# Gathering rows of x for the first eight groups while the K/V table is built, and a ring of 20

**Profile.** The page is one execution under the profiler, slowest core; times in us unless marked ns, Lnnn a source line. Parts: engine busy times, 40 slices in busy tenths (PEclk is TensorE's granted clock), DMA queues, the critical chain, the costliest instruction groups (busy, mean ns, idle before and its releaser), DMA issues.

```text
span 2138.3 us, 38997 instructions
## 1 busy us (share of the span) xinstructions
PE 1561.9 (73%) x10344; PEld 1302.1 (61%) x10345; DVE 1487.4 (70%) x3784; ACT 1335.3 (62%) x3293; POOL 1578.0 (74%) x1628
## 2 busy tenths in 40 slices
PE   7588777777677777767776777776767777777774
PEld 6467666655556666656655655665656666666664
DVE  5577777677767667667776776766776776776676
ACT  5487766656666666665665666666666666666663
POOL 1777777777777777777777777777777777777774
PEclk9698888889989888998887898888898888788787
DMA  8776555556556556555555665655655565555552
GB/s 253 225 223 187 171 160 165 161 163 169 161 160 172 163 161 165 163 166 157 168 163 155 168 168 162 166 165 163 163 165 160 162 169 161 165 165 164 162 165 79
DMA packets 281901, 358.35 MB, mean 168 GB/s; under 512 B 144624, under 2 KB 177599, under 8 KB 281682
## 3 DMA queue, kind: packets, MB, share of 16 engines
q0 software_dynamic: 77376, 211.39, 34.6%
q1 hardware_dynamic: 203730, 144.18, 24.7%
q10 hardware_dynamic: 576, 0.26, 0.0%
HBM read 339.69 MB, written 15.97 MB: 166 GB/s over the span
## 4 chain that ended last, share of the span: by engine, by line
PE 69%; issue 25%; DVE 2%; DMA 2%; ACT 1%; DVEq 0%; POOL 0%; ACTq 0%; SPq 0%; POOLq 0%
PE psW L626 25%; PE psE L606 22%; PE psT L590 10%; PE psF L598 7%; PE psQ L616 4%; DMA q_table<-q_stage 1%; PE psE L553 1%; DMA near_table<-kv 0%; POOL kv L492 0%; DVE acc L935 0%; DVEq L262 0%; DMA w_e<-in_L_gnn_WE_dram 0%; ACT kv L709 0%; DVE q_stage L849 0%; ACT hot L752 0%
## 5 line engine op out<-in xcount | busy, mean ns | idle before, releaser
L492 POOL DMA_INDIRECT kv<-kv_table,src_idx x1612 | 1574.3, 977 | 508.8 <-issue 480.4
L626 PE MATMUL psW<-msg,hot 128*128 128x136 f32 x3224 | 567.5, 329 | 527.3 <-issue 524.8
L626 PEld LDWEIGHTS psW<-msg,hot 128*128 128x128 f32 x3224 | 487.6, 225 | 573.7 <-issue 567.5
L965 DVE TENSOR_TENSOR prod<-kv,psE 128x512 f32<-128x512 f32 x403 | 276.4, 686 | 485.0 <-DMA kv<-kv_table,src_idx 300.5
L775 ACT ACTIVATE msg<-clipped 128x32 f32<-128x32 f32 x403 | 92.5, 229 | 712.9 <-DVE clipped L981 704.1
L606 PE MATMUL psE<-w_e,attrT 128*128 128x128 f32 x3224 | 516.0, 308 | 0.0
L752 ACT ACTIVATE hot<-iota,local 128x128 f32<-128x128 f32 x1612 | 508.8, 386 | 0.0
L606 PEld LDWEIGHTS psE<-w_e,attrT 128*128 128x128 f32 x3224 | 436.8, 211 | 111.7 <-issue 111.7
L757 ACT ACTIVATE hot<-hot,one 128x512 f32<-128x512 f32 x403 | 291.0, 722 | 13.1
L590 PE MATMUL psT<-ident,attr 128*128 128x128 f32 x1612 | 294.7, 315 | 4.4 <-ACT attrT L763 4.4
L1002 DVE TENSOR_TENSOR acc<-psW,acc 64x136 f32 x806 | 237.2, 294 | 87.3 <-PE psW L626 78.0
(11 more groups left out here) (103 smaller groups left out, 375.4 us busy)
## 6 DMA issues: line engine op xcount, KB each, us to landing
attr<-in_edge_attr_dram SPq DMA_DIRECT2D x403, 256.0 KB
kv<-kv_table,src_idx POOLq DMA_INDIRECT x1612, 3.1
q_near<-q_table SPq DMA_DIRECT2D x403, 32.0 KB
kv_table<-kv_stage SPq DMA_DIRECT2D x12, 512.0 KB, 3.7
q_table<-q_stage SPq DMA_DIRECT2D x12, 384.0 KB, 3.2
hot<-in_x_dram SPq DMA_DIRECT2D x12, 256.0 KB, 4.3
xT<-in_x_dram SPq DMA_DIRECT2D x8, 384.0 KB
out_dram<-xT SPq DMA_DIRECT2D x45, 64.0 KB
```

Source lines behind the costliest of these rows:

```text
L492: nc.gpsimd.indirect_dma_start(out=kv[:, g % RINGS, t, :], out_offset=None, in_=kv_table, in_offset=bass.IndirectOffsetOnAxis(ap=src_idx[: ...
L626: last = nc.tensor.matmul(psW[:, g % 2, 0:MW], hot[:, g % HOTS, t, :], msg[:, g % MSGS, t, :], start=(t == 0), stop=(t == TILES - 1))
L965: nc.vector.tensor_tensor(tiles, kv[:, u, :, 0:dim], psE[:, g % 2, :].rearrange("p (t d) -> p t d", d=dim), ALU.mult).then_inc(ke, 1)
```

**Timings so far.**

| what | value |
|---|---|
| median of 3 runs | 2137.22 us (2133.62 to 2142.01) |
| profiled execution, its own time | 2140.14 us |
| span of its profile | 2138.3 us |
| mean granted TensorE clock | 0.858 |
| GpSimd busy | 1578.0 us, 74% |
| TensorE matmul busy | 1561.9 us, 73% |
| VectorE busy | 1487.4 us, 70% |
| ScalarE busy | 1335.3 us, 62% |

**Task.**

```python
# x [6250, 128], src and dst [206250] (sorted by dst), edge_attr_128 [206250, 128], four weights [128, 128]
Qh, Kh, Vh = ((h @ W).reshape(N, 8, 16) for W in (WQ, WK, WV))
Eh = (edge_attr @ WE).reshape(-1, 8, 16)
score = einsum('ehd,ehd,ehd->eh', Kh[src], Qh[dst], Eh) / sqrt(16)
score = exp(clip(score, -5.0, 5.0))
msg = Vh[src] * score[:, :, None]
wV = segment_sum(msg, dst, num_segments=N)
Z = segment_sum(score, dst, num_segments=N)
h_out = wV / (Z[:, :, None] + 1e-06)
out = layernorm(x + h_out.reshape(N, 128))
```

**Change tried.** GpSimd gathers the rows of x (128 floats) for groups 0 to 7 into the V half of their ring slots as soon as their indices are in, and only then waits for the K/V table. While Q is projected, TensorE transposes these rows and multiplies them by the K and V weights, and ScalarE and VectorE copy the results into the same ring slots. The ring has 20 slots; the staging tiles of the K/V table now lie in slots 9 to 12 of it, and the scratch tiles for the destination features in slots 13 to 19. The destinations are put in tile order once, by VectorE, where before each reader did it. The mask for the repeated edges is made by GpSimd ahead of its gathers, and VectorE applies it with a maximum. The stores of the Q table go ahead of the places and features in SyncE's queue.

```diff
-RINGS = 16
+RINGS = 20
+EARLY_GROUPS = 8
+PROJECT_AT = (0, 1, 3, 4, 6, 7, 9, 10)
...
+    CHX = CH + EARLY_GROUPS
+
+    def products_of(c):
+
+        return 2 * c - (c >= CH)
+
+    def odd_copies(c):
+
+        return c - (c >= CH)
...
-        kv_stage = sb("kv_stage", [P, KV_STAGES, CW, 2 * dim])
...
+        early_xT = sb("early_xT", [P, 2, GROUP])
...
-        local_rows = rows[:, 0:GC * GROUP].rearrange("p (c e) -> p c e", c=GC)
...
-        spare = kv[:, RINGS - 5:RINGS, :, :].rearrange("p s t d -> p (s t d)")
+        repeated = msg[:, 0, :, :].rearrange("p t m -> p (t m)")[:, 0:GROUP]
+        SPARE = 7
+        kv_stage = kv[:, RINGS - SPARE - KV_STAGES:RINGS - SPARE, :, :]
+        assert EARLY_GROUPS <= RINGS - SPARE - KV_STAGES
+        spare = kv[:, RINGS - SPARE:RINGS, :, :].rearrange("p s t d -> p (s t d)")
         square = spare[:, 0:GC * GROUP].rearrange("p (c e) -> p c e", c=GC)
-        feat_rows = spare[:, GC * GROUP:GC * GROUP * 5 // 2].bitcast(BF16).rearrange("p (c f e) -> p c f e", c=GC, f=3)
...
-                first, n = b * TURN, min(TURN, G - 1 - b * TURN)
+                first, n = max(b * TURN, 2), min(TURN, G - 1 - b * TURN) - (2 if b == 0 else 0)
...
+            load_x(0)
+            sp.dma_start(src_idx[:, 0:2, :], src[0:2 * GROUP].rearrange("(u p t) -> p u t", u=2, p=P).bitcast(U32))\
+                .then_inc(idx_first, 16)
+            for c in range(1, XBUFS):
                 load_x(c)
...
-                if c == CH - 4:
-                    for b in range(3):
+                if c == 0:
+                    load_indices(0)
+                elif c == CH - 4:
+                    for b in range(1, 3):
...
-            pool.wait_ge(prep, 8)
-            last = local_rows[:, GC - 1, :]
-            nc.gpsimd.affine_select(out=last, in_=last, compare_op=ALU.is_ge, fill=REPEATED_EDGE,
-                                    base=LAST_ROW * 2 * GROUP - REPEATED, pattern=[[1, GROUP]],
-                                    channel_multiplier=-2 * GROUP).then_inc(masked, 1)
...
+            nc.gpsimd.memset(repeated, 0.0).then_inc(repeated_set, 1)
+            pool.wait_ge(repeated_set, 1)
+            nc.gpsimd.affine_select(out=repeated.rearrange("p (t q) -> p t q", t=TILES),
+                                    in_=repeated.rearrange("p (t q) -> p t q", t=TILES), compare_op=ALU.is_ge,
+                                    fill=REPEATED_EDGE, base=LAST_ROW * 2 * GROUP - REPEATED,
+                                    pattern=[[1, TILES], [TILES, P]], channel_multiplier=-2 * GROUP)\
+                .then_inc(repeated_ok, 1)
...
             def gather(g):
-                if g % TURN == 0:
+                if g == 0:
+                    pool.wait_ge(idx_first, 16)
+                elif g == 2:
+                    pool.wait_ge(idx_in[0], 16)
+                elif g % TURN == 0:
                     pool.wait_ge(idx_in[g // TURN % 4], (g // TURN // 4 + 1) * 16)
+                if g == EARLY_GROUPS:
+                    for i in range(KV_STAGES):
+                        pool.wait_ge(kv_stored[i], 16 * len(range(i, CH, KV_STAGES)))
                 if g == G - 1:
                     pool.wait_ge(idx_end, 16)
                 if g >= RINGS:
                     pool.wait_ge(msg_ok, g - RINGS + 1)
-                if g == RINGS - 5:
+                if g == RINGS - SPARE:
                     pool.wait_ge(near_stored, 16)
+                    pool.wait_ge(unturned, 1)
                 for t in range(TILES):
+                    if g < EARLY_GROUPS:
+                        nc.gpsimd.indirect_dma_start(
+                            out=kv[:, g, t, dim:2 * dim], out_offset=None, in_=x,
+                            in_offset=bass.IndirectOffsetOnAxis(ap=src_idx[:, g, t:t + 1], axis=0))\
+                            .then_inc(kv_in[g], 16)
+                        continue
                     nc.gpsimd.indirect_dma_start(
                         out=kv[:, g % RINGS, t, :], out_offset=None, in_=kv_table,
                         in_offset=bass.IndirectOffsetOnAxis(ap=src_idx[:, g, t:t + 1], axis=0))\
                         .then_inc(kv_in[g % RINGS], 16)
 
-            for i in range(KV_STAGES):
-                pool.wait_ge(kv_stored[i], 16 * len(range(i, CH, KV_STAGES)))
             for g in range(G):
...
-                pe.wait_ge(masked, 1)
-                pe.wait_ge(xT_ok, CH)
+                pe.wait_ge(prep, 9)
                 for t in range(TILES):
                     for c in range(GC):
-                        edges = local_rows[:, c, :].rearrange("g (p t) -> g t p", t=TILES)[:, t, :]
-                        last = nc.tensor.transpose(turn_bank[t][:, c * P:(c + 1) * P], edges, ident[:, :])
+                        last = nc.tensor.transpose(turn_bank[t][:, c * P:(c + 1) * P],
+                                                   local_rows[:, c, t * P:(t + 1) * P], ident[:, :])
...
+            def turn_nodes(c):
+                if c < CH:
+                    pe.wait_ge(x_at[c % XBUFS], 16 * (c // XBUFS + 1))
+                else:
+                    pe.wait_ge(kv_in[c - CH], TILES * 16)
+                if c >= 2:
+                    pe.wait_ge(xT_ok, c - 1)
+                for i in range(chunk_windows(c) if c < CH else TILES):
+                    if c < CH - 1:
+                        nodes = x_in[:, c % XBUFS, i, :]
+                    else:
+                        nodes = x_last if c == CH - 1 else kv[:, c - CH, i, dim:2 * dim]
+                    last = nc.tensor.transpose(psX[c % 2][:, i * P:(i + 1) * P], nodes, ident[:, :])
+                last.then_inc(x_tr, 1)
 
             def kv_products(c):
                 pe.wait_ge(xT_ok, c + 1)
                 if c == 0:
-                    pe.wait_ge(w_in, 64)
-                for i in range(0, chunk_windows(c), 2):
-                    pair = c * (CW // 2) + i // 2
-                    if pair >= 2:
-                        pe.wait_ge(kv_odd if pair % 2 else kv_even, pair // 2)
-                    for w in range(c * CW + i, min(c * CW + i + 2, WIN)):
-                        o = (w % 2) * 2 * dim
-                        last = nc.tensor.matmul(psE[:, pair % 2, o:o + 2 * dim], xT[:, w * P:(w + 1) * P],
+                    pe.wait_ge(w_kv_in, 32)
+                n = chunk_windows(c) if c < CH else TILES
+                for i in range(0, n, 2):
+                    if c >= 1:
+                        pe.wait_ge(kv_odd if i else kv_even, odd_copies(c) if i else c)
+                    for j in range(i, min(i + 2, n)):
+                        nodesT = xT[:, (c * CW + j) * P:(c * CW + j + 1) * P] if c < CH \
+                            else early_xT[:, c % 2, j * P:(j + 1) * P]
+                        last = nc.tensor.matmul(psE[:, i // 2, (j - i) * 2 * dim:(j - i + 1) * 2 * dim], nodesT,
                                                 w_kv[:, :], start=True, stop=True)
                     last.then_inc(kv_mm, 1)
...
             kv_products(CH - 1)
             turn_local()
-            turn_columns()
-            pe.wait_ge(places_ok, 1)
             pe.wait_ge(unturned, 1)
+            pe.wait_ge(w_in, 32)
             for c in range(CH):
                 q_products(c)
+                if c == 1:
+                    turn_columns()
+                if c in PROJECT_AT:
+                    early = CH + PROJECT_AT.index(c)
+                    turn_nodes(early)
+                    if early > CH:
+                        kv_products(early - 1)
+            kv_products(CHX - 1)
+            pe.wait_ge(places_ok, 1)
+            pe.wait_ge(kv_even, CHX)
+            pe.wait_ge(kv_odd, CHX - 1)
...
             def copy_x(c):
-                n = chunk_windows(c) * P
                 act.wait_ge(x_tr, c + 1)
-                nc.scalar.activation(xT[:, c * CW * P:c * CW * P + n], psX[c % 2][:, 0:n], ACT.Copy).then_inc(xT_ok, 1)
+                if c < CH:
+                    n = chunk_windows(c) * P
+                    to = xT[:, c * CW * P:c * CW * P + n]
+                else:
+                    n = GROUP
+                    to = early_xT[:, c % 2, :]
+                    if c >= CH + 2:
+                        act.wait_ge(kv_mm, products_of(c - 1))
+                nc.scalar.activation(to, psX[c % 2][:, 0:n], ACT.Copy).then_inc(xT_ok, 1)
 
             def copy_turned():
                 act.wait_ge(turned, 1)
...
                 last.then_inc(unturned, 1)
 
             def copy_kv(c):
-                act.wait_ge(kv_mm, 2 * c + 2)
-                if c >= KV_STAGES:
+                act.wait_ge(kv_mm, products_of(c) + 2)
+                if KV_STAGES <= c < CH:
                     act.wait_ge(kv_stored[c % KV_STAGES], c // KV_STAGES * 16)
-                nc.scalar.activation(kv_stage[:, c % KV_STAGES, 2:4, :],
-                                     psE[:, 1, :].rearrange("p (w d) -> p w d", w=2), ACT.Copy).then_inc(kv_odd, 1)
...
             copy_turned()
             first_part(0)
```

(131 more changed lines are left out.)

**After the run.** New time over old: 0.9805, so faster.

The changed kernel takes 2094.96 us (median of 8 runs, 2090.91 to 2099.58), the kernel before 2137.51 us (8 runs): ratio 0.9805, 95% interval 0.9789 to 0.982, or 42.6 us less. The profiled execution spans 2091.9 us at a mean granted clock of 0.885.

What follows compares the result with a forecast made beforehand. GpSimd's gathers were taken to bound the kernel: 2137.2 us before, less 38.8 us for the earlier start, plus 2 us for ring stalls, gave about 2100 us, range 2091 to 2113.

Steps and rivals of the forecast that it cites:

- GpSimd's gathers bound the kernel: Whole loop: GpSimd's gathers take 977 ns each plus 480.4 us of issue gaps, with only 10.9 us otherwise idle.
- 32 of them before the table is in come off the end: Before the table wait: 8 x 4 gathers done early, so everything on GpSimd comes 38 to 39 us earlier.
- the eight groups take 40.8 us and end near 46 us: Prologue: 32 early gathers at 1.275 us each, the first starting at about 5.5 us.
- the table then holds GpSimd until 52.5 us: After the early gathers: GpSimd waits for the K/V table, itself delayed by about 2 us.
- The 1.275 us per gather: Gather pace: (1574.3 + 480.4) / 1612 us, or 5.1 us per group, also applied to the early gathers.
- the added DMA traffic delays the table by about 2 us: First 50 us: 2 MB of added reads on a DMA side already busy for 0.83 of that time.
- the loop starts at 97 to 103 us: Q phase: added transposes, products and copies fit into waits of up to 8.75 us, so the edge loop starts no later.
- a ring of 20 just holds the lead: Loop start: some 18 groups behind the gathers; gather 20 due near 113 us, first messages done by about 107.
- about 2 us of stalls: Ring in the loop: an allowance of 2 us added to the forecast time.
- 4.1 was assumed: Edge loop: about 4.1 us per group, so that it catches up with the gathers near 500 us.
- The start: Gathers from the table: their earlier start takes 38.8 us off the kernel's time.
- The danger that was called the strongest: Prologue and Q phase: DMA contention and added work start the loop 35 us later, the full ring stops GpSimd; 2138 us.

**Why the prediction came out right, and which steps of it were off.**

The forecast was 2100 us (2091 to 2113), faster; measured 2094.96 us against 2137.51.

- **That GpSimd's gathers bound the kernel, and that 32 of them before the table is in come off the end: right.** This is the main cause: GpSimd issues its gathers with no wait of more than 0.3 us from the first to the last, and the first now starts before the table is in. The first gather of group 8 moved from 91.21 to 53.23 us, 38.0 us, and the last gather of all starts 46.6 us earlier. With the early gathers left out and all else of the change kept, the ring of 20 too, the kernel took 2136.23 us, ratio 0.9997 to the one before: the early gathers bring 41.3 us.
- **That the eight groups take 40.8 us and end near 46 us, and that the table then holds GpSimd until 52.5 us: wrong.** They took 47.9 us, until 53.2, and the table was never waited for. That 53.2 lies so near 52.5 is in part luck: the cost of the early gathers was put too low by 7.1 us, and the wait of 6 us that was expected behind them did not come. The 1.275 us per gather came from the loop. In the prologue VectorE runs instructions of 0.6 to 2.3 us that read two SBUF operands, or one in a scalar operation, and a gather that starts under one ends 0.82 us after it. With four more two-operand instructions of 2.3 us there, four gathers took 2.02 us each; with four one-operand reductions of the same length, seven took 0.94.
- **That the added DMA traffic delays the table by about 2 us: borne out roughly, in single executions.** The DMA engines were busy 0.94 of the first 50 us, against 0.87 with the early gathers left out (0.83 in the kernel before). By the landing events in the traces the table's last store was in at 50.9 us, against 47.6 us with the early gathers left out (50.2 before). In those two kernels GpSimd's first gather from the table followed 0.9 and 0.3 us behind the landing, so that here it could have come at 51.2 to 51.8 us, by estimate. The delays of the early gathers, 7.9 us in all, thus cost only about 1.4 to 2.0 us of the start: for the rest GpSimd would have waited for the table.
- **That the loop starts at 97 to 103 us: off by 5 us.** VectorE's first product of the loop started at 107.58 us (96.42 before). With the early gathers and their projection left out it started at 92.04, so that they cost 15.5 us there. ScalarE waited 32.2 us in all for the K/V products in the first 120 us, against 9.9 us before. TensorE, ScalarE and VectorE interleave the projection with the Q phase in a fixed order; that this order makes the wait is likely, and no run shows it. The later start cost nothing, since the ring still had room.
- **That a ring of 20 just holds the lead, with about 2 us of stalls: right, but for the stalls.** The slot of group 0 was free 2.5 us before group 20 needed it, and no gather waited. With 16 slots GpSimd stood still for 21.04 us at group 16 and the kernel took 2116.75 us. The messages of the first 100 groups took 4.25 us each where 4.1 was assumed, and VectorE caught up at about 537 us instead of 500.
- **The rest: not foreseen.** The forecast's gain was 36.8 us; measured were 42.6. The start brought 38.0 where 38.8 was forecast, the 2 us of stalls did not come, and 42.6 - 38.0 = 4.6 us are left. In the two profiled executions, whose spans lie 46.4 us apart, 8.4 are left. They are not in the tail (22.4 us behind the last gather against 22.2) but in the pace of the loop: gathers held under VectorE's message product, and the few others that came late, add up to 42.4 us of delay against 51.0 before. Why fewer meet it is open. The three profiled executions with early groups and 20 slots have 41.7 to 44.2 us; the one before, the one without early groups and the one with 16 slots (its ring wait taken off) have 45.6 to 51.0. The longer lead of GpSimd over VectorE is at most a small part of it: 5.8 of the 8.6 us lie behind group 100, where the lead is three groups in both kernels.

The danger that was called the strongest, a full ring from a late start of the loop, was real: 11 us of later start were spent and 2.5 us of room were left.

**What to carry to other kernels.**

Where one engine issues without a pause from its first instruction to near the end, work moved into the time before its first instruction comes off the total nearly one for one (38.0 us for 32 gathers that the loop would have done in 40.8); ask then how far ahead the buffers let it run, as the lead is lost where they are full (21.0 us of 38 with 16 slots). Price an instruction from the stage it moves into, not from the stage it leaves: the same gather took 1.28 us in the loop and 1.50 us on average in the prologue. When the busiest engine is GpSimd with indirect DMAs, look at what VectorE runs at the moment each one starts.

**What the runs showed of the hardware.**

- An indirect DMA of 128 rows on GpSimd takes 0.94 to 0.95 us plus a gap of 0.30. One that starts under VectorE's message product, which reads two SBUF operands, ends 0.82 us after that instruction: mean 1.221 us with 0.3 to 0.5 us of the instruction left, 1.390 us with 0.5 to 0.7 left, in the trace before. Under the first product of each group, of the same length but with one operand in PSUM, it takes 0.945 us in both cases.
- Only the start is exposed. When the message product started inside a running gather (283 times before), the gather took 0.946 us on average and the product 0.685, both undisturbed.
- Reductions over SBUF (146 gathers under those of the loop before took 0.94 to 0.96 us) and copies out of PSUM (six gathers in the changed kernel, 0.94 to 0.95 us) do not hold it. A one-operand scalar instruction does, the comparison of line 943 of the changed kernel, which took 1.21 us for 2048 elements where the two-operand ones took 2.28. The Trainium skill, "SBUF — State Buffer", section "SBUF: two separate sides", says that VectorE instructions in a 2-port mode or with two SBUF inputs, the latter only against GpSimd operations that read SBUF, exclude GpSimd from a shared pair of ports for their whole length. By that rule these gathers, which read their indices from SBUF, would be held, and the traces agree for both kinds, if the comparison at twice the pace is taken as one of a 2-port mode; the rule also has a VectorE instruction wait for a GpSimd one that started first, which the 0.685 us products show no sign of here.
- In the whole loop before, the gathers held under the message product make 48.5 us of 2138.3, more than the change brought.
